# Causal mask of the long attention: one mask run at the end of a step in place of two around the turns

## The chip, the cores and the metric

The kernel runs on one core of a Trainium2 chip. The metric is the device time of one execution in microseconds (us), lower is better. A core has five engines with queues of their own: TensorE (PE, matmuls; PEld is its weight load), VectorE (DVE), ScalarE (ACT), GpSimd (POOL) and SyncE (SP, which only issues DMAs here). Each engine works off its own list of instructions in order; a wait for a semaphore stands in that list and holds everything behind it.

## The reference, cut to what matters

The program is a chain of eight blocks over 32 batches of 128 rows of 128 features. The change concerns the causal attention inside the last block (`_L3_ffn_ref`), which the kernel calls L4:

```python
x = rmsnorm(x, norm1_w)                 # 32 batches, t = 128 rows, d = 128
q = (x @ Wq.T).reshape(b, t, 16, 8).transpose(0, 2, 1, 3)
latent = layernorm(x @ Wdkv.T, ln_g, ln_b)
k, v = ...                              # from latent, 16 heads of 8
q, k = apply_rope(q), apply_rope(k)
scores = einsum('bhqd,bhkd->bhqk', q, k) / sqrt(8)
scores = where(causal, scores, -inf)
out = einsum('bhqk,bhkd->bhqd', softmax(scores), v)
return out.transpose(0, 2, 1, 3).reshape(b, t, d) @ Wo.T
```

## The kernel before, in words

Five attentions (L0 to L4) are written by the same functions, one per engine: `attention_tensor` (PE), `attention_vector` (DVE), `attention_scalar` (ACT), `attention_gpsimd` (POOL). Each is a software pipeline that `whole_steps` runs: in step t the stage of lag n works on item t - n, one item being one batch. L4 has 32 items, 16 heads, an output product (`post`), and keeps its scores in PSUM in the layout "pairs". It alone has `cut_later` true. Its data are ready in SBUF, and its loop issues no DMA; the only DMAs of the stage are two loads of weights for the next stage, issued at its start.

An item's scores are computed twice. First the raw scores, of which only the row maximum is wanted: four groups of four heads, groups 0 and 1 in PSUM banks 0 and 1, groups 2 and 3 in banks 4 and 5. Before a pair of banks gets its raw scores, it is filled with the causal mask: `mask_tiles` issues eight 32x32 matmuls of 512 columns which write 0 or -1e30 (L722), and the raw score matmuls (L703) add to that. DVE takes the maximum of each pair (`take_max`, L380). A pair may be overwritten only when that maximum has been read: `raw_free(b, g)` makes PE wait until `max_taken` has counted the maximum of the same pair for item b - 1. Then the final scores, transposed, with the maximum subtracted (L671, L713), in banks 2 and 3 for one half and again for the other; ACT takes the exponential of each half (`exps`, L574), POOL zeroes what lies above the diagonal (`cut`, L518), and PE multiplies with the values (`weighted`, L860).

One step of PE, in the order in which the code writes it:

1. `halves(.., 0)`: raw scores of item t - 2 in banks 0 and 1, and final scores of item t - 4, groups 2 and 3, in banks 2 and 3.
2. `turns`: the output product of item t - 8 (L783), the sums of item t - 6 (L827), the transposes of item t - 7's output (L800), of item t - 1's queries and keys (L807, L808) and of item t - 3's maxima (L776).
3. `mask_whole` of item t - 2: the mask for banks 4 and 5, after a wait for the second maximum of item t - 3, which DVE took in the step before.
4. `halves(.., 1)`: raw scores of item t - 2 in banks 4 and 5, and final scores of item t - 4, groups 0 and 1, again in banks 2 and 3, which need the exponential of groups 2 and 3 to be over.
5. `weighted` of item t - 5.
6. `mask_strips` of item t - 1: the mask for banks 0 and 1, after a wait for the first maximum of item t - 2, which DVE took early in this step.

DVE's order in a step is fixed as well (`step` in `attention_vector`, for L4): first maximum of item t - 2, then `take_o` of item t - 6 (L423, L429), `add_post` of item t - 8 (L436 and the statistics, L264), `take_qT` and `take_kT` of item t - 1 (L394, L408), `take_oT` of item t - 7 (L414), and last the second maximum of item t - 2 (L380 again). ACT's order: exponential of groups 2 and 3, `take_nmT` (L552), exponential of groups 0 and 1, `take_pv` (L580). POOL's: `split_max` (L499, L500), `cut` of the second half, `copy_v` (L507), `cut` of the first.

Of the kernel before, what the change touches and what calls it, by code (L numbers as in the profile page):

```python
# [123 lines left out]
def build(nc, t_in, out):  # L124
    with ExitStack() as ctx_:
# [192 lines left out]
        def raw_bank(L, b, g):  # L318

            return (4 * b + g) % 3 if BANKS[L] == "ring" else 4 * (g // 2) + g % 2  # L320
# [291 lines left out]
        def attention_tensor(pe, L, count, heads, mask_parts, mask, post_w):  # L612
# [9 lines left out]
            cut_later = L == "L4"  # L622
            four = [128, per, 128]

            def raw_free(b, g):

                if raw_jobs(L) == 4:
                    if 4 * b + g >= 3:
                        pe.wait_ge(*after("max_taken", 4 * b + g - 2))
                elif b and g % 2 == 0:  # L630
                    pe.wait_ge(*after("max_taken", (b - 1) * 2 + g // 2 + 1))
# [86 lines left out]
            def mask_tiles(b, groups):  # L718

                for j in range(4):  # L720
                    for g in groups:
                        nc.tensor.matmul(ps[32 * j:32 * j + 32, raw_bank(L, b, g), 0:N], identb[rows_of(g), rows_of(g)],  # L722
                                         mask(g, j).unsqueeze(1).broadcast_to([32, per, 128]), start=True, stop=False,
                                         skip_group_check=True)

            def mask_strips(b, k):

                for a in range(2):
                    raw_free(b, a)
                if cut_later:  # L730
                    mask_tiles(b, (0, 1))
                    return
                for a in range(2):
                    for part in range(mask_parts):
                        for j in range(4):
                            nc.tensor.matmul(ps[32 * j:32 * j + 32, raw_bank(L, b, a), 0:N], identb[:, 32 * j:32 * j + 32],
                                             mask(k, part).unsqueeze(1).broadcast_to(four), start=part == 0, stop=False,
                                             skip_group_check=True)

            def mask_whole(b, k):  # L740

                for a in range(2):
                    raw_free(b, 2 + a)
                if cut_later:
                    mask_tiles(b, (2, 3))
                    return
                for a in range(2):
                    for part in range(mask_parts):
                        nc.tensor.matmul(ps[:, raw_bank(L, b, 2 + a), 0:N], identb[:], mask(k, part).unsqueeze(1).broadcast_to(four),
                                         start=part == 0, stop=False, skip_group_check=True)  # L750
# [91 lines left out]
            def weighted(b, k):  # L842
                done(pe, "v_ready", b, count)
                done(pe, "pv_ready", b - 1, count)
                if L not in LOW:
                    done(pe, "nmT_ready", b + 2, count)
                elif post:
                    done(pe, "x_updated", b - 3, count)
                done(pe, "o_scaled", b - 1, count)
                ready = "probs_masked" if cut_later else "probs_ready"  # L850
                for half in (1, 0):
                    each = 1 if cut_later else final_jobs(L) // 2
                    if each:
                        pe.wait_ge(*after(ready, (b * 2 + (2 - half)) * each))
                    elif half:
                        pe.wait_ge(*after(ready, b + 1))
                    for i in range(deep):
                        for j in range(4):
                            h = half * G + deep * j + i
                            last = nc.tensor.matmul(ps[32 * j:32 * j + 32, 7, 128 * half:128 * half + 128],  # L860
                                                    v_tile(k % 2, heads, 4 * half + j, i),
                                                    probs[:, k % 2, 128 * h:128 * h + 128], start=i == 0,
                                                    stop=i == deep - 1)
                last.then_inc(sem("weighted"), 1)

            def step(items):
                second = 5 if BANKS[L] == "items" else 4
                if 2 in items or second in items:
                    halves(items.get(2), items.get(second), 0)
                if any(lag in items for lag in range(1, TURN_LAG[post] + 1)):  # L870
                    turns({lag: it for lag, it in items.items() if lag})
                if mask_parts and 2 in items:
                    mask_whole(*items[2])
                if 2 in items or 4 in items:
                    halves(items.get(2), items.get(4), 1)
                if 5 in items:
                    weighted(*items[5])
                if mask_parts and 1 in items:
                    mask_strips(*items[1])
                if L == "L0" and min(items) >= 3:  # L880
                    sum_products(pe, min(items) - 3)
            whole_steps(pe, count, TURN_LAG[post], step)


# [122 lines left out]
        def sum_products(pe, part):  # L1007

            if part == 0:
                pe.wait_ge(sem("l0_weights"), 32)  # L1010
                pe.wait_ge(*after("max_taken", raw_jobs("L0") * B))
                pe.wait_ge(sem("biases_split"), 1)
                for c in range(5):
                    nc.tensor.matmul(bias_spot(c), bias_parts[:, :, c], identb[:], start=True, stop=True)
            for c in range(8 * part, 8 * part + 8):
                last = nc.tensor.matmul(ps[:, 2, 0:128], kv_all[:, c, 0:128], kv_all[:, c, 128:256],
                                        start=c == 0, stop=c == 31)
            if part == 3:
                last.then_inc(sem("wc_ready"), 1)
# [1349 lines left out]
```

## Time and profile before

| | us |
|---|---|
| median of 3 runs | 1390.89 (1388.12 to 1391.46) |
| the profiled execution | 1391.13 |
| its span, first to last instruction | 1389.1 |

| engine | busy us | share of the span | instructions |
|---|---|---|---|
| PE | 1217.6 | 88% | 13743 |
| PEld | 832.4 | 60% | 13751 |
| DVE | 940.6 | 68% | 2794 |
| ACT | 588.4 | 42% | 1311 |
| POOL | 289.8 | 21% | 799 |

The mean granted clock of TensorE over the span is 0.928 of full speed. Busy times are sums over an execution of many stages; L4 lies between about 917 and 1116 us of the span. Matmul ends are modelled in the records, and neighbouring matmuls overlap, so the starts of groups of matmuls are the better guide. In a row of the time line, "0.41 PE L722 ... x8" is a group of eight instructions merged, with start and length in us; what stands in brackets is the idle time of that engine just before the group and the instruction that ended it.

### The profile page before, as it was taken

Reading aid. Unit: us, or ns where it says so; the run is one execution under the profiler, and the core shown is the slowest. Engines: PE = TensorE matmul, PEld = TensorE weight load, DVE = VectorE, ACT = ScalarE, POOL = GpSimd, SP = SyncE. Lnnn points to the kernel's source line nnn. Section 1 sums busy time; section 2 is a strip of 40 time slices with the busy share of each in tenths; the row PEclk is TensorE's granted clock in tenths of the full one; section 3 lists DMA queues with packets and bytes.
Section 4 is the critical chain, followed back from the end, with each engine's and each line's share of the span. In section 5 each row is a group of like instructions: output and inputs, shape, how many; then the busy total and the mean of one; then the engine's idle time right before and its main releaser. Section 6 shows DMA issues by size and latency. Waiting matters only on the chain. (4 is left out here: it accounts for less than half of the span.)

```text
span 1389.1 us, 36629 instructions
## 1 busy us (share of the span) xinstructions
PE 1217.6 (88%) x13743; PEld 832.4 (60%) x13751; DVE 940.6 (68%) x2794; ACT 588.4 (42%) x1311; POOL 289.8 (21%) x799
## 2 busy tenths in 40 slices
PE   3999998837958997988798997889999969999998
PEld 2888876725536774444576885458888634444443
DVE  4678839986365775999776885756777545555554
ACT  2688855651234663222343554844444411111111
POOL 1122220220311331000121221434555400000000
PEclk9999998967976998999898998879999969999999
DMA  9500000000000003000000000020000000000000
GB/s 288 152 4 3 3 3 1 2 1 1 2 1 2 3 3 122 1 1 1 1 1 2 3 3 2 1 62 3 3 3 3 2 1 8 8 8 8 8 8 15
DMA packets 26948, 25.84 MB, mean 19 GB/s; under 512 B 5664, under 2 KB 22816, under 8 KB 26528
## 3 DMA queue, kind: packets, MB, share of 16 engines
q1 hardware_dynamic: 25776, 23.43, 5.6%
q8 instruction: 111, 1.82, 0.6%
q14 instruction: 53, 0.43, 0.1%
q10 hardware_dynamic: 1008, 0.16, 0.1%
HBM read 21.49 MB, written 2.10 MB: 17 GB/s over the span
## 5 line engine op out<-in xcount | busy, mean ns | idle before, releaser
L671 PE MATMUL ps<-qTm,kT 32*128 32x512 f32 (+1 forms) x1024 | 251.5, 555 | 2.0 <-ACT probs L574 1.6
L703 PE MATMUL ps<-kT,qTm 32*128 32x128 f32 x3200 | 251.6, 292 | 0.8 <-DVE kT L408 0.8
L703 PEld LDWEIGHTS ps<-kT,qTm 32*128 32x128 f32 x3200 | 227.7, 203 | 6.1 <-issue 3.4
L1954 PE MATMUL ps<-kv_all,ctx_all 128*128 128x512 f32 x256 | 134.1, 605 | 5.2 <-DVE kv_all L1867 5.2
L1891 ACT ACTIVATE kv_all<-ps,b_col 128x512 f32<-128x512 f32 x64 | 44.0, 687 | 215.9 <-PE ps L1932 215.9
L1932 PE MATMUL ps<-q_all,ctx_all 128*128 128x512 f32 x256 | 132.3, 600 | 0.0
L380 DVE TENSOR_REDUCE neg_max<-ps 128x8 f32<-128x1024 f32 x72 | 87.9, 1221 | 59.8 <-PE ps L703 59.7
L1867 DVE TENSOR_SCALAR kv_all<-ps,b_col 128x512 f32<-128x512 f32 x64 | 48.0, 750 | 116.4 <-PE ps L1932 116.4
L574 ACT ACTIVATE probs<-ps 128x1024 f32<-128x1024 f32 x72 | 73.8, 1024 | 120.0 <-PE ps L713 120.0
L860 PE MATMUL ps<-probs,v_wide 128*32 128x128 f32 x3200 | 117.2, 280 | 4.9 <-DVE o_sb L429 1.7
L499 POOL CAST nm<-neg_max 128x16 bf16<-128x16 f32 (+1 forms) x132 | 27.0, 204 | 425.0 <-DVE neg_max L367 157.0
L671 PEld LDWEIGHTS ps<-qTm,kT 32*128 32x128 f32 x1024 | 85.7, 190 | 48.6 <-issue 39.8
L375 DVE TENSOR_REDUCE neg_max<-ps 128x4 f32<-128x512 f32 x128 | 82.2, 684 | 35.9 <-PE ps L703 35.8
L394 DVE TENSOR_TENSOR qTm<-ps,hmask 128x512 f32<-128x512 f32 (+1 forms) x132 | 73.3, 555 | 35.5 <-ACT nmT L552 20.1
L570 ACT ACTIVATE probs<-ps,bias_col 128x512 f32<-128x512 f32 x128 | 81.0, 684 | 37.1 <-PE ps L713 37.1
L713 PE MATMUL ps<-nmT,sel_max 32*128 32x128 bf16 x1600 | 96.6, 219 | 0.0
L860 PEld LDWEIGHTS ps<-probs,v_wide 128*32 128x32 f32 x3200 | 81.3, 111 | 20.1 <-issue 6.9
L1529 PE MATMUL ps<-tap_w,xqT 128*128 128x512 f32 x192 | 89.5, 603 | 0.6 <-issue 0.2
L1932 PEld LDWEIGHTS ps<-q_all,ctx_all 128*128 128x128 f32 x256 | 49.1, 192 | 61.3 <-issue 61.3
L564 ACT ACTIVATE probs<-ps,bias_col 128x1024 f32<-128x1024 f32 x64 | 71.3, 1115 | 31.8 <-PE ps L713 31.8
L827 PE MATMUL ps<-pv_pick,pv 128*128 128x72 f32 (+1 forms) x528 | 81.6, 277 | 0.7 <-ACT pv L580 0.6
L580 ACT ACTIVATE pv<-ps 128x256 f32<-128x256 f32 x132 | 50.7, 384 | 71.3 <-PE ps L860 71.3
(375 smaller groups left out, 2601.3 us busy)
## 6 DMA issues: line engine op xcount, KB each, us to landing
ctx_all<-in_ctx SPq DMA_DIRECT2D x4, 1024.0 KB, 10.5
ctx_all<-in_ctxT SPq DMA_DIRECT2D x2, 2048.0 KB, 10.7
x_all<-in_x SPq DMA_DIRECT2D x4, 512.0 KB, 6.9
out<-x_all SPq DMA_DIRECT2D x8, 256.0 KB, 2.3
ctx_all<-in_W1T SPq DMA_DIRECT2D x1, 1024.0 KB, 5.2
tap_w<-in_conv_wT SPq DMA_DIRECT2D x1, 768.0 KB, 6.9
w_l<-in_w SPq DMA_DIRECT2D x2, 256.0 KB, 2.9
above<-in_c_above SPq DMA_DIRECT2D x1, 256.0 KB, 3.4
```

Of the source, the lines that this page charges most:

```text
L375: nc.vector.tensor_reduce(neg_max[:, k, per * g:per * g + per], ps[:, raw_bank(L, b, g), 0:N].rearrange("p (h k) -> p h k", h=per), AX.X, ...
L380: nc.vector.tensor_reduce(neg_max[:, k, H2 * u:H2 * u + H2].rearrange("p (a h) -> p a h", a=2), ps[:, 4 * u:4 * u + 2, 0:N].rearrange("p a ...
L570: nc.scalar.activation(probs[:, k % 2, N * g:N * (g + 1)], ps[:, final_bank(L, b, g), 0:N], ACT.Exp, bias=bias).then_inc(sem("probs_ready" ...
L574: nc.scalar.activation(probs[:, k % 2, 2 * N * u:2 * N * (u + 1)].rearrange("p (a n) -> p a n", a=2), ps[:, 2:4, 0:N], ACT.Exp, bias=bias) ...
L671: nc.tensor.matmul(ps[:, bank, at:at + N], kT[rows_of(g), k, :], qTm[rows_of(g), k, 0:N], start=True, stop=False, skip_group_check=True)
L703: last = nc.tensor.matmul(dst, qTm[rows_of(g), k, 128 * i:128 * i + 128], kT[rows_of(g), k, :], start=False, stop=True, skip_group_check=True)
L713: last = nc.tensor.matmul(dst, sel_max[rows_of(g), i, :], nmT[rows_of(g), k, :], start=False, stop=True, skip_group_check=True)
L827: last = nc.tensor.matmul(ps[:, 7, 256 + W * half:256 + W * half + W], pv[:, k % 2, 128 * half:128 * half + 128], pv_pick[:, 0 if heads == ...
L860: last = nc.tensor.matmul(ps[32 * j:32 * j + 32, 7, 128 * half:128 * half + 128], v_tile(k % 2, heads, 4 * half + j, i), probs[:, k % 2, 1 ...
L1529: last = nc.tensor.matmul(dst, xqT[:, k % 2, tap:tap + 128], tap_w[:, tap, :], start=False, stop=tap == 2)
L1932: nc.tensor.matmul(ps[:, c % 2, :], w_up[:, c, :], xm_T[:, k, :], start=True, stop=True).then_inc(sem("mo_hidden"), 1)
L1954: nc.tensor.matmul(ps[:, 4 + e % 2, :], w_down[:, c, :], hid[:, c % 4, :], start=c % 4 == 0, stop=c % 4 == 3).then_inc(sem("mo_down"), 1)
```

## The change

`mask_whole` of L4 moves. Before, it stood between the turns and the second halves, for item t - 2. Now it stands right behind `mask_strips` at the end of the step, for item t - 1, the same item as the strips. What each of the two issues is unchanged, `raw_free` included. The one other attention with a mask on its raw scores (L1) has `cut_later` false and keeps the old order.

```diff
@@ -869,7 +869,7 @@
                     halves(items.get(2), items.get(second), 0)
                 if any(lag in items for lag in range(1, TURN_LAG[post] + 1)):
                     turns({lag: it for lag, it in items.items() if lag})
-                if mask_parts and 2 in items:
+                if mask_parts and not cut_later and 2 in items:
                     mask_whole(*items[2])
                 if 2 in items or 4 in items:
                     halves(items.get(2), items.get(4), 1)
@@ -877,6 +877,8 @@
                     weighted(*items[5])
                 if mask_parts and 1 in items:
                     mask_strips(*items[1])
+                    if cut_later:
+                        mask_whole(*items[1])
                 if L == "L0" and min(items) >= 3:
                     sum_products(pe, min(items) - 3)
```

## Rows read from the trace of the kernel before

**Rows 1.** Stretches: window, length, busy us (x instructions) PE, PEld, DVE, ACT, POOL; PEclk, DMA, GB/s

```profile
960.35:965.80 5.45, 5.45 (x118) 4.43 (x115) 4.29 (x10) 2.65 (x5) 2.81 (x5) 1.00 0.02 5
...
1096.40:1101.86 5.46, 4.75 (x68) 2.98 (x65) 1.52 (x6) 2.87 (x6) 2.89 (x6) 1.00 0.02 5
...
943.00:944.00 1.00, 1.00 (x24) 0.92 (x22) 0.86 (x1) 0.94 (x1) 0.07 (x1) 0.50 0.06 16
...
245.00:255.00 10.00, 8.51 (x65) 7.23 (x64) 9.94 (x59) 7.22 (x24) 2.74 (x6) 1.00 0.01 2
```

**Rows 2.** Waits of PE, 915 to 1116 us: waited for, us, times, longest

```profile
PE ps L671 <- ACT probs L574: 1.6, 5, 0.7
```

**Rows 3.** Time line of PE: one step, and the mask run ending step 32

```profile
960.35 0.41 PE L722 MATMUL ps<-causal,identb 32*32 32x512 bf16 x8
960.69 0.70 PE L671 MATMUL ps<-qTm,kT 32*128 32x512 f32 x2
...
961.97 0.49 PE L783 MATMUL ps<-w_o,oT 128*128 128x128 f32 x2
...
963.17 0.41 PE L722 MATMUL ps<-causal,identb 32*32 32x512 bf16 x8
963.51 0.70 PE L671 MATMUL ps<-qTm,kT 32*128 32x512 f32 x2
...
964.79 1.08 PE L860 MATMUL ps<-probs,v_wide 128*32 128x128 f32 x32
...
966.14 0.70 PE L671 MATMUL ps<-qTm,kT 32*128 32x512 f32 x2
...
1091.15 0.41 PE L722 MATMUL ps<-causal,identb 32*32 32x512 bf16 x8
```

**Rows 4.** Time line of DVE in the same step: the maxima

```profile
962.08 1.22 DVE L380 TENSOR_REDUCE neg_max<-ps 128x8 f32<-128x1024 f32 x1 [1.10 <-PE ps L703]
...
965.22 1.22 DVE L380 TENSOR_REDUCE neg_max<-ps 128x8 f32<-128x1024 f32 x1
...
967.53 1.22 DVE L380 TENSOR_REDUCE neg_max<-ps 128x8 f32<-128x1024 f32 x1 [1.10 <-PE ps L703]
```

**Rows 5.** Time line of ACT in the same step: the first exponential

```profile
962.16 1.02 ACT L574 ACTIVATE probs<-ps 128x1024 f32<-128x1024 f32 x1 [1.29 <-PE ps L713]
```

**Rows 6.** Time line of releases of PE, and the page's group of L375

```profile
946.30 1.02 ACT L574 ACTIVATE probs<-ps 128x1024 f32<-128x1024 f32 x1 [1.27 <-PE ps L713]
...
947.38 0.70 PE L671 MATMUL ps<-qTm,kT 32*128 32x512 f32 x2
...
28.86 1.29 DVE L375 TENSOR_REDUCE neg_max<-ps 128x4 f32<-128x512 f32 x2 [1.03 <-PE ps L703]
...
29.69 0.61 PE L696 MATMUL ps<-nmT,sel_bias 32*128 32x512 bf16 x2 [0.87 <-DVE neg_max L375]
...
L375 DVE TENSOR_REDUCE neg_max<-ps 128x4 f32<-128x512 f32 x128 | 82.2, 684 | 35.9 <-PE ps L703 35.8
```

**Rows 7.** Time line of the ramp: steps 2, 4 and 6

```profile
922.85 0.62 PE L722 MATMUL ps<-causal,identb 32*32 32x512 bf16 x8
...
922.96 1.23 DVE L380 TENSOR_REDUCE neg_max<-ps 128x8 f32<-128x1024 f32 x1 [0.91 <-PE ps L703]
923.40 2.08 PE L703 MATMUL ps<-kT,qTm 32*128 32x128 f32 x16
...
931.79 1.02 ACT L574 ACTIVATE probs<-ps 128x1024 f32<-128x1024 f32 x1 [5.27 <-PE ps L713]
...
935.22 1.23 DVE L380 TENSOR_REDUCE neg_max<-ps 128x8 f32<-128x1024 f32 x1 [1.25 <-PE ps L703]
...
936.67 1.22 PE L671 MATMUL ps<-qTm,kT 32*128 32x512 f32 x2 [0.65 <-ACT probs L574]
...
948.76 1.23 DVE L380 TENSOR_REDUCE neg_max<-ps 128x8 f32<-128x1024 f32 x1
...
950.01 0.70 PE L671 MATMUL ps<-qTm,kT 32*128 32x512 f32 x2
```

## The prediction

> **What bounds the kernel now.** I read the page first, as the table above has it: TensorE (PE) is busy for 88% of the span and VectorE (DVE) for 68%. That is an average over stages, so I then went to the stage that the edit touches, the only one with `cut_later` true: L4, the causal attention, from 917 to 1116 us. In the table of stretches one of its steps takes 5.45 us, PE is busy for all of it at the full granted clock, 1.00, which is the 2.4 GHz level, and DVE for 4.29 us (first row of [rows 1]). The steps repeat to the hundredth: the mask run that ends step 8 starts at 960.35 us and the one that ends step 32 at 1091.15, 130.80 us apart, which is 24 steps of 5.45 [rows 3]. The list of waits has almost nothing for PE over the whole stage; the largest one inside the loop is 1.6 us in all, on the exponentials [rows 2]. So in steps 8 to 32 PE's own stream of instructions sets the step, and DVE, ACT and POOL have slack. How much slack DVE has, and where it lies, decides this change.
>
> The reader should see one step on both engines [rows 3, 4]. PE, by start times: strips mask 960.35; first halves 960.69; turns 961.97; whole mask 963.17; second halves 963.51; weighted sum 964.79; next step's first halves 966.14. Between two starts lie 0.34 (either mask run), 1.28 (either halves), 1.20 (turns), and 1.01 us (weighted). DVE starts the first maximum of the step at 962.08, 1.39 us after the first halves began, runs seven smaller operations, and starts the second maximum at 965.22; it ends 1.22 us later, at 966.44. Then it idles until the next step's scores let it start at 967.53, with 1.10 us put down to the score matmuls; no other idle time of DVE stands in the step. From the first maximum's start to the second one's end DVE needs 966.44 - 962.08 = 4.36 us, in a fixed order. The second maximum is late because it is last in that order: its own scores, from the second halves, end before 964.79.
>
> **The change part by part.** Removed: in the middle of a step, eight 32x32 mask matmuls for banks 4 and 5 and a wait for the second maximum of the previous step's item. That wait cost nothing: the maximum ended some 2.2 us earlier. Added: the same eight matmuls at the end of the step, behind the strips, for the item that comes next. Counts of instructions, DMAs and operations on the other engines do not change; no DMA is issued in this loop, so SP is not passed, and POOL's queue is as before.
>
> What moves is the wait. The banks of item b may be overwritten when the maximum of item b-1 has been read, and at the new place item b-1 is the one whose scores this very step made. So `mask_whole` now waits, at the end of step t, for the maximum that DVE ends last in step t. Behind it on PE's queue stand the eight mask matmuls and then the first halves of step t+1, and DVE's first maximum of step t+1 waits for these. That closes a loop through both engines.
>
> *Middle of the step.* Without the mask run the second halves could start 0.34 us earlier, at 963.17. They also need banks 2 and 3, which the exponential empties from 962.16 to 963.18 [rows 5]. The nearest release, exponential to the same matmul, is 946.30 + 1.02 = 947.32 to 947.38, 0.06 us [rows 6]. So they start at 963.24: 0.27 is gained and 0.07 lost. DVE does not notice; it takes up these scores only at 965.22.
>
> *End of the step.* From 963.24 the halves (1.28), the weighted sum (1.01) and the strips (0.34) end at 965.87. The maximum ends at 966.44. The release of PE by a maximum is not seen in this stage; the nearest row is the same pair of engines in the first attention, where the first of two maxima starts at 28.86 and ends, by the mean of its line, 0.68 later at 29.54; PE starts at 29.69: 0.15 us [rows 6]. The lower end is the 0.06 above. I take 0.15, since it has the same releaser. The whole mask then starts at 966.59, 0.72 us after PE was free, and the next first halves at 966.93 instead of 966.14: **+0.79 us per step**. The loop gives the same: 4.36 (DVE) + 0.15 + 0.34 (mask) + 1.39 (halves until DVE starts) = 6.24 us, against 5.45. With 0.06 it is +0.70. Steps 8 to 32 are 25: 25 x 0.79 = 19.8 us (17.5 at the lower end).
>
> *The ramp.* Steps 2 to 7 have fewer stages, and up to step 5 the granted clock is 0.50, the 1.2 GHz level (third row of [rows 1]). In step 2 there is no weighted sum to cover the maximum. Before, the strips start at 922.85, the maximum at 922.96, the next halves at 923.40. With the mask run (0.55 here, 922.85 to 923.40) gone from the middle the maximum runs from 922.41 to 923.64, the whole mask starts at 923.79, the halves at 924.34: +0.94, and step 3 has the same shape: +0.94. In step 4 the exponential ends at 931.79 + 1.02 = 932.81, so that the second halves can start at 932.87, only 0.09 before their old place; the maximum of 935.22 then ends at 936.36, and 936.36 + 0.15 + 0.55 = 937.06 against 936.67 gives +0.39. Step 5 has the weighted sum at the slow clock and hides the wait; only the moved run counts, 0.34 less 0.09: +0.25. Step 6: the maximum ends at 948.76 + 1.23 = 949.99, plus 0.15 and 0.34 is 950.48 against 950.01: +0.47, and step 7, of the same build, is taken at that too [rows 7]. Together, rounded, 3.5 us. In step 1 the added run falls into an idle gap and costs nothing; after step 32 no mask is left, and the exponentials hold what the removed run would free.
>
> **Sum:** 19.8 + 3.5 = +23.2 us on the profiled execution's 1391.13 us, 1414.4. That execution lies 0.24 above the median shown, so the forecast for the median is **1414.1 us**.
>
> **The rivals.** *Covered wait, no change.* If the maximum came before 965.87 the step would be 5.45 + 0.07, and the stage 25 x 0.07 = 1.8 us longer: 1392.7. For it speaks DVE's 1.10 us idle time per step; against it, that this idle time lies after the second maximum, where it cannot be used. DVE would have to end 0.72 us sooner with nothing removed from its order. Chance 0.03.
>
> *Faster: one run in place of two.* The second run uses the other row groups of the array (64 to 127, the strips 0 to 63) and could ride beside the first. Its price is the 0.34 us that a run takes; less the 0.07, 0.27 in 31 steps is 8.4 us: 1382.5. It decides from the point at which the maximum ends before the strips start, at 965.53; it ends 0.91 us later, so the second run starts alone. Chance 0.05. The Trainium skill, "TensorEngine Tiling (Array Packing)", section Tiling Modes (Key Properties), speaks for this side: a change of the tiling mode drains the engine, and one merged run per step means one change fewer. By that rule alone the step would shorten; the trace shows only the 0.34 us of a whole run, with no row that splits off a drain.
>
> *The clock falls.* With 0.72 us idle in each 6.24, PE is busy for 88%. If the granted clock went to 0.50, PE's work would stretch; the only block that the rows show at both levels is the mask run, 0.55 against 0.34, and 5.45 x 0.55 / 0.34 is 8.8 us, 2.6 above the 6.24: 25 x 2.6 = 64 us, about 1479. Against it: the clock stayed at 1.00 where PE was busy 8.51 of 10 us, and in the tail of this stage, 4.75 of 5.46 us with the same matmuls less the scores and masks [rows 1]. For it: in the ramp the clock was 0.50 with PE busy throughout (third row of [rows 1]). Chance 0.05 for the whole stage. Milder, the added gaps of steps 2 to 4 delay the rise by one to three steps of +2.6: 1417 to 1422, chance 0.09. The Trainium skill, "TensorE: Matmul & The Clock Gate", section "A second HAM failure mode: psum-queue depth-cycling", holds that short idle spells between groups of matmuls, as PSUM banks are cycled, make the clock swing between its two levels. By it the time would lie between 1414 and 1479; the two stretches just named do not agree with it.
>
> **How the numbers follow.** The forecast has 0.78 and its own range is 1410 to 1416: 2.3 us down for the shorter release, 2 down if the ramp costs half, 2 up or down for the spread of the runs. The rivals have 0.03, 0.05, 0.09 and 0.05. The range for 8 in 10 is 1407 to 1421: it takes in a ramp that costs nothing at the short release, and the rise delayed by up to two steps. About 0.3% (4.2 us) is what a measurement of this kernel can tell from no change: faster 0.05, same 0.03, slower 0.92.
>
> **What would show it.** Each step right: in the waits of PE a new line, the mask matmuls waiting for the maximum, some 0.7 us in each of about 25 steps; mask runs in pairs; steps of 6.2 us; DVE without idle time between its operations except some 1.9 us before the first maximum; the clock at 1.00. Wrong: steps of 5.5 us or less, mask runs of sixteen without a gap, or a clock of 0.50 beyond step 8. A much smaller release than 0.15 would show as steps of 6.1 us.

## The result, and the profile after

The changed kernel takes 1409.15 us (median of 4 runs, 1407.24 to 1411.22) against 1390.14 us of the kernel before (median of 4): +19.0 us, a ratio of 1.0138 with a 95% interval of 1.0116 to 1.016. The forecast was 1414.1, with 1407 to 1421 for 8 in 10 and slower at 0.92: the direction, the mechanism and the range for 8 in 10 held. The rise was 4 us smaller than the sum, and the median lies 0.9 us below the narrower range that the forecast gave itself, 1410 to 1416.

The profiled execution after takes 1411.22 us, with a span of 1409.2. Its own comparison is with the profiled execution before, 1391.13 and 1389.1: +20.1 us of span.

One step of the time line of PE, starts and lengths in us, answers to [rows 3]:

```profile
995.74 0.41 PE L722 MATMUL ps<-causal,identb 32*32 32x512 bf16 x8 [0.55 <-DVE neg_max L380]
...
996.08 0.70 PE L671 MATMUL ps<-qTm,kT 32*128 32x512 f32 x2
...
997.36 0.49 PE L783 MATMUL ps<-w_o,oT 128*128 128x128 f32 x2
...
998.62 0.70 PE L671 MATMUL ps<-qTm,kT 32*128 32x512 f32 x2
...
999.90 1.08 PE L860 MATMUL ps<-probs,v_wide 128*32 128x128 f32 x32
...
1000.91 0.41 PE L722 MATMUL ps<-causal,identb 32*32 32x512 bf16 x8
1001.86 0.41 PE L722 MATMUL ps<-causal,identb 32*32 32x512 bf16 x8 [0.54 <-DVE neg_max L380]
```

From one whole mask to the next, 995.74 to 1001.86, are 6.12 us, where there were 5.45. All that PE does between has kept its length: halves 1.28 (996.08 to 997.36), turns 1.26 to the second halves at 998.62, which the exponential now holds by 0.06, halves 1.28, weighted sum 1.01. Then the strips go out at 1000.91, and the whole mask stands 0.95 us after them instead of following at once, so that a steady step still has two mask runs and not the one that the title names. The bracket names what ended the wait: the maximum. The exponential of the middle, on ACT:

```profile
997.54 1.02 ACT L574 ACTIVATE probs<-ps 128x1024 f32<-128x1024 f32 x1 [2.23 <-PE ps L713]
```

It ends at 998.56, 0.06 us ahead of the second halves.

The maxima on DVE in the same step, answering to [rows 4]:

```profile
997.46 1.23 DVE L380 TENSOR_REDUCE neg_max<-ps 128x8 f32<-128x1024 f32 x1 [1.77 <-PE ps L703]
...
1000.59 1.21 DVE L380 TENSOR_REDUCE neg_max<-ps 128x8 f32<-128x1024 f32 x1
...
1003.57 1.22 DVE L380 TENSOR_REDUCE neg_max<-ps 128x8 f32<-128x1024 f32 x1 [1.77 <-PE ps L703]
```

The second maximum ends at 1000.59 + 1.21 = 1001.80 and the whole mask starts at 1001.86, 0.06 us later. From that mask to the next first maximum, 1003.57, are 1.71 us (0.34 of mask and 1.37 of halves), and from 997.46 to 1001.80 DVE has its 4.34 us. The sum, 4.34 + 0.06 + 1.71 = 6.11, is the step. The idle time of DVE grew from 1.10 to 1.77 us, all of it before the first maximum.

The waits of PE from 900 to 1140 us (waited for, us, times, longest) have the new line at the top, and the stretch of one step, with the columns of [rows 1], shows PE busy for 5.58 of 6.12 us at the full clock:

```profile
PE ps L722 <- DVE neg_max L380: 15.7, 28, 0.8
PE ps L671 <- ACT probs L574: 2.5, 9, 0.4
```

```profile
1001.86:1007.98 6.12, 5.58 (x114) 4.43 (x115) 4.28 (x9) 2.65 (x4) 2.81 (x5) 1.00 0.01 3
```

The ramp, answering to [rows 7]: step 1, where no wait applies, and steps 2, 4 and 6 of PE and DVE.

```profile
918.45 0.43 PE L722 MATMUL ps<-causal,identb 32*32 32x512 bf16 x16
...
923.02 0.63 PE L722 MATMUL ps<-causal,identb 32*32 32x512 bf16 x8
923.13 1.22 DVE L380 TENSOR_REDUCE neg_max<-ps 128x8 f32<-128x1024 f32 x1 [0.24 <-PE ps L703]
924.41 0.63 PE L722 MATMUL ps<-causal,identb 32*32 32x512 bf16 x8 [0.76 <-DVE neg_max L380]
924.96 2.08 PE L703 MATMUL ps<-kT,qTm 32*128 32x128 f32 x16
...
938.81 0.63 PE L722 MATMUL ps<-causal,identb 32*32 32x512 bf16 x8 [0.48 <-DVE neg_max L380]
939.37 1.22 PE L671 MATMUL ps<-qTm,kT 32*128 32x512 f32 x2
...
947.29 0.65 PE L722 MATMUL ps<-causal,identb 32*32 32x512 bf16 x16
...
953.04 0.77 PE L722 MATMUL ps<-causal,identb 32*32 32x512 bf16 x16
953.75 0.70 PE L671 MATMUL ps<-qTm,kT 32*128 32x512 f32 x2
```

The wait stands in the ramp too, with 0.76 us in step 2 and 0.48 in step 4. In steps 1 and 5 the maximum is done in time, and the sixteen matmuls go out in one run of 0.43 us (0.65 at half the clock), hardly longer than eight; in step 6 the merged group is 0.77 us long, with a short wait inside. The first halves of step 8 start 41.24 us after the stage's first matmul (959.36 less 918.12), where they started 37.95 after it before (955.24 less 917.29): the ramp costs 3.29 us.

**The account of the profiled span.** Ramp +3.29; steps 8 to 32, 25 x 0.67 = +16.8; the tail of the stage -1.05, worked out below; the start of the stage +0.83 and what follows it +0.3, in code that is the same in both. Together +20.2 of the +20.1 us. These are parts of one execution of each kernel, and those of the ramp and the tail differ from run to run, as the part on the prediction shows.

### The profile page after: what moved, and what is told of

It is laid out like the page before. It is cut to its first block and busy times, and to the rows that moved or that the text cites. A ratio compares the mean times of both kernels' runs of the same rounds, so it can differ in the third digit from the quotient of the medians.

```text
span 1409.2 us, 36637 instructions
## 1 busy us (share of the span) xinstructions
PE 1221.1 (87%) x13751; PEld 831.9 (59%) x13751; DVE 939.7 (67%) x2794; ACT 587.8 (42%) x1311; POOL 288.5 (20%) x799
## 5 line engine op out<-in xcount | busy, mean ns | idle before, releaser
L375 DVE TENSOR_REDUCE neg_max<-ps 128x4 f32<-128x512 f32 x128 | 82.2, 683 | 36.2 <-PE ps L703 36.1
L394 DVE TENSOR_TENSOR qTm<-ps,hmask 128x512 f32<-128x512 f32 (+1 forms) x132 | 73.2, 555 | 35.4 <-ACT nmT L552 20.1
L860 PEld LDWEIGHTS ps<-probs,v_wide 128*32 128x32 f32 x3200 | 81.3, 111 | 20.1 <-issue 6.9
```

The lines of the kernel that those rows point to most:

```text
L375: nc.vector.tensor_reduce(neg_max[:, k, per * g:per * g + per], ps[:, raw_bank(L, b, g), 0:N].rearrange("p (h k) -> p h k", h=per), AX.X, ...
L394: nc.vector.tensor_tensor(qTm[:, k, 0:N].rearrange("p (i q) -> p i q", i=per), ps[:, 6, 0:128].unsqueeze(1).broadcast_to([128, per, 128]), ...
```

## The experiments

The theory is the loop: a step lasts as long as DVE's fixed order up to the end of the second maximum, the release, the whole mask and the first halves. The rival is lost cover: PE's own list got worse, because the run in the middle no longer hides the exponential and two runs stand in a row, and the maximum only happens to end then. They differ in what a change on DVE alone does. Each time stands beside runs of the kernel before on the same chip. The 1409.15 us of the changed kernel are from other runs, so the comparisons with it rest mainly on the steps in the traces.

**Moving two operations on DVE behind the maximum.** In the changed kernel:

```diff
-            def add_post(b, k):
+            def add_post(b, k, measured=True):
...
-                    measure(dve, after("x_updated"), b, stream)
+                    if measured:
+                        measure(dve, after("x_updated"), b, stream)
...
-                        at(8, add_post)
+                        at(8, add_post, L != "L4")
...
-                if post:
+                if post and L != "L4":
                     at(7, take_oT)
...
                 at(2, take_max, 1)
+                if L == "L4":
+                    at(7, take_oT)
+                    at(8, lambda b, k: measure(dve, after("x_updated"), b, z_all))
```

> The changed kernel with another order on DVE in L4: the copy of the turned output (take_oT) and the row statistics of add_post stand behind the second maximum and no longer before it. Nothing is left out. Theory (DVE loop: a step is DVE's fixed run of operations up to the end of the second maximum, plus the release of PE, the whole mask and the first halves): by the spacing of starts in the changed kernel the two operations take 0.20 and some 0.31 us, so the step falls from 6.12 to about 5.6 us, 25 steps, about -12 us against the changed kernel: 1397, and the idle time of PE before the whole mask falls from 0.55 to about 0.1 us. Rival (lost cover: the time went because the middle of the step no longer hides the exponential and because two runs in a row cost more, the maximum only happens to end then): PE's list is unchanged, so the step stays at 6.1 us, 1409.

Measured: 1396.18 us, ratio 1.0051 (1.0031 to 1.0071), +6.9 instead of +19.0. Its DVE time line, and the mask on PE:

```profile
999.40 1.22 DVE L380 TENSOR_REDUCE neg_max<-ps 128x8 f32<-128x1024 f32 x1 [1.37 <-PE ps L707]
...
1002.02 1.22 DVE L380 TENSOR_REDUCE neg_max<-ps 128x8 f32<-128x1024 f32 x1
1003.15 0.28 DVE L414 COPY oT<-ps 128x128 f32<-128x128 f32 x1
1003.35 0.28 DVE L264 BATCH_NORM_STATS2 stats_all<-ctx_all 128x6 f32<-128x128 f32 x1
1005.01 1.22 DVE L380 TENSOR_REDUCE neg_max<-ps 128x8 f32<-128x1024 f32 x1 [1.37 <-PE ps L707]
...
1002.85 0.85 PE L726 MATMUL ps<-causal,identb 32*32 32x512 bf16 x16
1003.63 0.70 PE L675 MATMUL ps<-qTm,kT 32*128 32x512 f32 x2
```

The first maxima of two steps, 999.40 and 1005.01, are 5.61 us apart. PE's list is the one of the changed kernel, and two thirds of the loss are gone: the rival does not hold as the cause. The loop still sets the step: the second maximum ends at 1002.02 + 1.22 = 1003.24, and with 0.06 for the release and 0.34 for the whole mask the next halves come at 1003.64 (1003.63 in the trace). So the group of sixteen takes 0.78 us until these halves, where a run without a wait takes 0.37 (see what the merged run would be worth, below). The time line merges across the wait, and the list of waits shows only 2.3 us of it in the whole stage. Where a wait is short, read it from the starts.

**Shortening the maximum.** In the changed kernel:

```diff
+                keys = 64 if L == "L4" and u else 128
...
-    ps[:, 4 * u:4 * u + 2, 0:N].rearrange("p a (h k) -> p a h k", h=per),
+    ps[:, 4 * u:4 * u + 2, 0:N].rearrange("p a (h k) -> p a h k", h=per)[:, :, :, 0:keys],
```

> The changed kernel with the second maximum of L4 taken over the first 64 of each head's 128 keys only (the rest is left out of that maximum). Theory (DVE loop): the operation falls from 1.21 to about 0.68 us, the length of the other maximum over 512 columns, so the step falls by 0.53 us to 5.6, 25 steps, about -13 us against the changed kernel: 1396. Rival (lost cover): no change, 1409.

Measured: 1393.66 us, ratio 1.0033 (1.002 to 1.0046).

```profile
1001.14 1.22 DVE L381 TENSOR_REDUCE neg_max<-ps 128x8 f32<-128x1024 f32 x1 [1.77 <-PE ps L704]
...
1004.28 0.68 DVE L381 TENSOR_REDUCE neg_max<-ps 128x8 f32<-128x512 f32 x1
1006.74 1.22 DVE L381 TENSOR_REDUCE neg_max<-ps 128x8 f32<-128x1024 f32 x1 [1.77 <-PE ps L704]
```

The operation fell by 0.53 us and the step by 0.52, from 6.12 to 5.60. DVE's idle time stayed at 1.77: what leaves its order leaves the step.

**One more operation, in both kernels.** Ahead of the second maximum:

```diff
+                if L == "L4":
+                    at(2, lambda b, k: nc.vector.tensor_copy(row32[:, k % 2, :], ident[:]))
                 at(2, take_max, 1)
```

> The changed kernel with one more DVE operation in each step of L4, a copy of 128x128 numbers into an unused tile right before the second maximum. Theory (DVE loop): the copy's time, 0.2 to 0.3 us, is added to every step: 31 x 0.2 to 0.3 = +6 to +9 us against the changed kernel, 1415 to 1418. Rival (lost cover): no change, 1409.

> The kernel before with the same additional DVE copy. Theory: PE sets the step there and DVE idles 1.10 us in each, so nothing changes, 1390, and the idle time of DVE falls by the copy's length. If it cost as much here as in the changed kernel, DVE would have been a bound before as well and the theory of the loop would be wrong.

Measured: 1412.52 us in the changed kernel, ratio 1.0175 (1.0152 to 1.0197); 1389.71 in the kernel before, ratio 1.0004 (0.9993 to 1.0014). The time lines of DVE, first the changed kernel, then the kernel before:

```profile
999.53 1.22 DVE L380 TENSOR_REDUCE neg_max<-ps 128x8 f32<-128x1024 f32 x1 [1.77 <-PE ps L705]
...
1002.67 0.22 DVE L471 COPY row<-ident 128x128 f32<-128x128 f32 x1
1002.80 1.22 DVE L380 TENSOR_REDUCE neg_max<-ps 128x8 f32<-128x1024 f32 x1
1005.79 1.22 DVE L380 TENSOR_REDUCE neg_max<-ps 128x8 f32<-128x1024 f32 x1 [1.77 <-PE ps L705]
```

```profile
1002.78 0.22 DVE L471 COPY row<-ident 128x128 f32<-128x128 f32 x1
1002.91 1.22 DVE L380 TENSOR_REDUCE neg_max<-ps 128x8 f32<-128x1024 f32 x1
1005.09 1.23 DVE L380 TENSOR_REDUCE neg_max<-ps 128x8 f32<-128x1024 f32 x1 [0.96 <-PE ps L705]
```

The copy moves the maximum by 0.13 us, less than its length, since neighbours overlap. In the changed kernel the step grows by as much (6.26, from 999.53 to 1005.79) while the idle time stays at 1.77; in the kernel before the step stays at 5.45 and the idle time shrinks, 1.10 to 0.96. The same work is free in one and paid in the other. This is read from the steps; the times alone do not separate the two changed kernels, 1409.70 to 1414.41 us with the copy and 1407.24 to 1411.22 without. The size expected, +6 to +9, was too large, because I took the length and not the spacing, and 31 steps where the loop holds in 25: 25 x 0.14 is 3.5 us, and the medians are 3.4 apart.

**What the merged run would be worth.** Both edits of the first two experiments together:

> The changed kernel with both of the last edits: the late order on DVE, and the second maximum of L4 over 64 of 128 keys (the rest left out of that maximum). Each alone gave steps of 5.61 and 5.60 us. Theory (DVE loop): together the loop would be 6.12 - 0.51 - 0.52 = 5.09 us, less than PE's own list, so PE is the bound again and the true price of the merged run shows. If the second run of eight rides beside the first (sixteen took 0.43 us together in the changed kernel's first step, eight 0.41), the step is 5.45 - 0.31 + 0.06 = 5.20 us, about 1383. Rival (two runs in a row cost 0.34 us each): 5.45 + 0.06 = 5.51 us, about 1391.

Measured: 1383.66 us, ratio 0.9953 (0.9936 to 0.997). The maxima (DVE) and the mask run (PE):

```profile
998.94 1.23 DVE L381 TENSOR_REDUCE neg_max<-ps 128x8 f32<-128x1024 f32 x1 [1.49 <-PE ps L708]
...
1001.57 0.68 DVE L381 TENSOR_REDUCE neg_max<-ps 128x8 f32<-128x512 f32 x1
...
1004.13 1.23 DVE L381 TENSOR_REDUCE neg_max<-ps 128x8 f32<-128x1024 f32 x1 [1.49 <-PE ps L708]
...
1002.39 0.43 PE L727 MATMUL ps<-causal,identb 32*32 32x512 bf16 x16
1002.76 0.70 PE L676 MATMUL ps<-qTm,kT 32*128 32x512 f32 x2
```

A step of 5.19 us, longer than the 5.09 of the loop: the second maximum ends at 1002.25, before the mask run starts at 1002.39, and PE's list sets the step. Sixteen matmuls hold PE for 0.37 us, eight for 0.34. That is the faster rival's mechanism, and it was real; only its condition, that the maximum be done in time, was not met by the change.

**The merged run in the middle.** In the kernel before:

```diff
                 if mask_parts and 2 in items:
                     mask_whole(*items[2])
+                if cut_later and 1 in items:
+                    mask_strips(*items[1])
...
-                if mask_parts and 1 in items:
+                if mask_parts and not cut_later and 1 in items:
                     mask_strips(*items[1])
```

> The kernel before with one run of sixteen in the other place: the strips' mask goes right behind the whole mask between the turns and the second halves, nothing stands at the end of the step. It waits there for the first maximum of the same step, which in the kernel before ends at 963.30, 0.13 us after the turns. Nothing is left out. Theory (a merged run is nearly free, a wait counts by when DVE ends): strips from 963.36, second halves at 963.70 instead of 963.51, 0.34 saved at the end, so the step is 5.30 us, 25 x 0.15 = -4 us: 1385. Rival (no overlap of the two runs): second halves at 963.85, step 5.45, 1389. Rival (the exponential's cover alone decides): it is covered again, so 1389 or less.

Measured: 1395.82 us, ratio 1.0048 (1.0031 to 1.0065), slower, where I expected 1385. PE first, then the exponential on ACT:

```profile
1001.79 0.60 PE L722 MATMUL ps<-causal,identb 32*32 32x512 bf16 x16
...
1002.31 0.70 PE L671 MATMUL ps<-qTm,kT 32*128 32x512 f32 x2
...
1004.94 0.70 PE L671 MATMUL ps<-qTm,kT 32*128 32x512 f32 x2 [0.27 <-ACT probs L574]
...
1003.77 1.02 ACT L574 ACTIVATE probs<-ps 128x1024 f32<-128x1024 f32 x1 [1.60 <-PE ps L713]
```

The middle came out as worked out: 0.52 us from the mask run to the halves. The end did not, and the step is 5.63 us (first halves at 999.31 and 1004.94). With no strips behind the weighted sum the first halves come too early for the other exponential, which ends at 1003.77 + 1.02 = 1004.79; they start at 1004.94, and the 0.34 us of the strips turn into a wait. So the cover matters, at the place that I had not looked at: at the end of the step nearly all of the 0.34 us of the strips cover a wait for the exponential, and in the middle the run covers 0.06 to 0.07.

**Leaving mask runs out.** In the kernel before, the whole mask alone (`if mask_parts and not cut_later and 2 in items:` ahead of `mask_whole`, and `start=cut_later and g > 1` in the raw score matmuls), then both (the same condition ahead of `mask_strips`, and `start=cut_later`):

> The kernel before without the whole mask in L4: the mask run between the turns and the second halves is left out (those raw scores start their banks themselves, so the maximum of groups 2 and 3 is over all keys), the strips stay. No wait is added. It measures the lost cover by itself. Theory: the exponential holds the second halves by 0.07 us, so 0.27 of the 0.34 us are gained in each step: 5.18 us, 31 x 0.27 = about -8 us, 1381. Rival (lost cover is what made the changed kernel slower): the step stays at 5.45 us or grows, 1389 or more.

> The kernel before without either mask run in L4: the maxima are over all keys and only POOL's cut after the exponential applies the causal mask. Theory: PE's list loses 0.68 us a step and the exponential takes 0.07, so 4.84 us, still above DVE's 4.36; 25 x 0.61 and a ramp of some 3 us: about -18, 1371. Rival (another engine becomes the bound, DVE or the path from the maximum through POOL to the turns): 5.2 us or more, 1383.

Measured: 1383.34 us, ratio 0.995 (0.9932 to 0.9969), and 1380.35 us, ratio 0.9924 (0.9906 to 0.9941). DVE without the whole mask, one first maximum and the next but one; then DVE and PE without either:

```profile
997.27 1.22 DVE L380 TENSOR_REDUCE neg_max<-ps 128x8 f32<-128x1024 f32 x1 [0.83 <-PE ps L703]
...
1007.63 1.23 DVE L380 TENSOR_REDUCE neg_max<-ps 128x8 f32<-128x1024 f32 x1 [0.82 <-PE ps L703]
```

```profile
1000.03 1.23 DVE L380 TENSOR_REDUCE neg_max<-ps 128x8 f32<-128x1024 f32 x1 [0.89 <-PE ps L703]
...
1003.82 0.70 PE L671 MATMUL ps<-qTm,kT 32*128 32x512 f32 x2 [0.27 <-ACT probs L574]
...
1005.21 1.23 DVE L380 TENSOR_REDUCE neg_max<-ps 128x8 f32<-128x1024 f32 x1 [0.82 <-PE ps L703]
```

Both steps are 5.18 us: 10.36 over two, and 5.18. Without the whole mask 0.27 us are gained, as worked out, which bounds the price of its lost cover at 0.07. Taking the strips away as well gains nothing in the steady step, because PE waits for the exponential in their place (0.27 us by the bracket, the whole 0.34 by the starts). The 3 us between the two times come from outside these steps. In the two profiled executions, 1.8 us apart, the ramp up to the first output product takes 39.53 us with the strips and 35.73 without, with the granted clock at its lower level for 27.3 and 20.5 us of it; a later start of the stage (1.36) and a longer tail (0.78) take back part of that. How much of the ramp's gain is the strips and how much the clock is not separated. My 4.84 us for the step without masks missed the same exponential as in the run before. This last kernel is the fastest of all: it leaves the mask out of the maxima, so the shift of the softmax is a maximum over all keys, and rows whose allowed scores lie far below a masked one could lose precision that the kernel before keeps; no run here tests that.

## Why the prediction was right

- *PE sets the step before, DVE has slack at the wrong end.* Held. The copy that was free before and paid after shows both halves of it.
- *The wait moves onto the last maximum of the same step and closes a loop.* Held, by three doses on DVE alone: +0.13, -0.50 and -0.53 us of its order gave +0.14, -0.51 and -0.52 us of step.
- *Size of the step.* The mis-sized term is the release of PE by the maximum: I took 0.15 us from the first attention, and 0.06 was measured (1001.80 to 1001.86), the lower end of the bound. The other terms are each 0.02 us shorter (4.34 for 4.36 on DVE, 1.71 for 1.73 from the mask to the next maximum), so the step grew by 0.67 and not 0.79 us, 3.0 us less over 25 steps. The row that I had set aside, an exponential releasing the same engine in the same stage, had the right number, but not as a rule: at the end of a step the same release took 0.15 us (the merged run in the middle).
- *Ramp.* 3.29 us against 3.5. Its parts differ more: steps 2 to 4 gave 1.87 and not 2.27, and step 6 gave +0.71 (947.87 to 953.75, against 5.17 us before), since part of it still ran at the lower clock. The low spell, 23.9 us before by the shares of the stretches at its ends, lasted 27.3 us after. That looks like the milder clock rival, below its smallest size, but that the added gaps caused it is not shown: the kernel without the whole mask, which adds no wait, has a spell of 27.3 us too. With the additional copy, where the waits in steps 2 and 4 are as long as here or longer (0.77 and 0.90 us), the clock was back at 1.00 from 931.9 to 935.3 us, and the low level lasted 20.5 us in all. The ramp goes along: from the stage's first matmul to its first output product it took 39.23 us before, 42.52 after, and 40.51 with the copy, although its loop is the longer one. So the agreement of 3.29 with 3.5 is in part luck.

```profile
944.00:945.00 1.00, 1.00 (x20) 0.93 (x14) 0.08 (x1) 0.00 (x0) 0.10 (x1) 0.50 0.00 0
948.00:949.00 1.00, 1.00 (x18) 1.00 (x22) 0.00 (x0) 0.00 (x0) 0.34 (x2) 0.70 0.00 0
```

  These are stretches of the changed kernel; before, the stretch 943 to 944 was the last one at 0.50 [rows 1]. One of the changed kernel with the copy, in step 4:

```profile
932.00:933.00 1.00, 0.65 (x14) 0.65 (x18) 0.65 (x2) 0.47 (x2) 0.63 (x1) 1.00 0.00 0
```

- *Clock falling through the stage.* Did not happen: 1.00 with PE idle 0.54 us in every 6.12. The section "A second HAM failure mode: psum-queue depth-cycling" of the Trainium skill's "TensorE: Matmul & The Clock Gate", which has the clock swing over such idle spells, does not fit steps 8 to 32; their idle spells are of that kind, and the clock held.
- *Faster rival.* Its mechanism exists (0.37 us for sixteen against 0.34 for eight), its condition failed by what was forecast. How much of the 0.31 us saved is the drain that "TensorEngine Tiling (Array Packing)" of the Trainium skill, section Tiling Modes, puts on a change of the tiling mode, no run here separates.
- *Not foreseen.* The tail of the stage takes 1.05 us less (22.06 us from the product of step 33, 1113.66, to the last one, against 23.11): the clock fell only after its last product (L783 at 1135.72, 0.46 us long), where before the last two products already ran at 0.77 us. It goes with the time at which the clock falls, and it need not come from the change: with the copy in the kernel before, PE's list being the same, the tail took 22.14 us.

## What to carry to other kernels

Before a wait is moved, look for the instruction that it will then wait for and at what time the other engine's fixed order lets that end, not for how busy that engine is: DVE was idle for a fifth of each step and still became the bound. When two engines wait for each other once per step, add up the loop. Here what was taken out of DVE's part came off the step one for one, until PE's list was the longer of the two (5.19 us where the loop would have been 5.09), and moving operations behind the one that is waited for was as good as making it faster. And a block of work that is taken from between a producer and its consumer may have hidden a wait, here 0.06 us in the middle and nearly 0.34 at the end of a step; look at every gap it leaves, also at the one that the edit is not about.

## What the runs showed of the hardware

At the full granted clock sixteen 32x32 matmuls of 512 columns on all four row groups hold TensorE for 0.37 us to the start of what follows, eight on two row groups for 0.34 us. On DVE a 128x128 copy of 0.22 us delays what follows by 0.13 us, so the recorded length overstates what it adds to the chain. In this stage PE started 0.06 us after the recorded end of a maximum (1001.80 to 1001.86), 0.06 us after that of an exponential in the middle of a step (998.56 to 998.62), and 0.15 us after that of an exponential at the end of one (1004.79 to 1004.94); so the releaser alone does not decide it, and why they differ stays open.
